# Attention and warp on one core: the warp stage's VectorE work divided anew among its steps

## The diff under test

The y hats (`y_diff` on VectorE, Abs and Relu on ScalarE) are made in four pieces of 3, 3, 3 and 4 steps instead of two of 6 and 7. ScalarE makes the first two and a half pieces at its steps 10 to 12, the rest at steps 0 and 2 of the unit that uses them. The two instructions that normalise the input leave `prep` and become `norm`, which runs at steps 11 and 12 of the unit before (for the unit two ahead). `prep` starts at step 2 instead of 0 and is dealt differently; the interpolation weights (`weights`) move from `prep`'s end to step 1 of the unit that uses them, `take_count` from step 0 to the end of the unit before, and `combine` takes two steps instead of three. TensorE's and ScalarE's parts move forward with that.

```diff
-        HIDDEN_AT, FLOW_AT, TRANSPOSES_AT, TURN_AT, COUNT_AT = 2, 3, 4, 6, STEPS_U - 1
-        RELU_AT, HATS_AT = 3, STEPS_U - 2
-        FINISH_AT = 7
-        PREP_QUOTA = (2, 0, 0, 0, 1, 2, 2, 1, 3, 2, 3, 2, 2) + (0,) * (STEPS_U - 13)
-        COMBINE_QUOTA = (1, 2, 2) + (0,) * (STEPS_U - 3)
+        HIDDEN_AT, FLOW_AT, TRANSPOSES_AT, TURN_AT, COUNT_AT = 0, 1, 3, 4, STEPS_U - 1
+        RELU_AT, FINISH_AT = 1, 6
+        PREP_QUOTA = (0, 0, 1, 1, 2, 2, 1, 2, 1, 1, 2, 2, 3)
+        COMBINE_QUOTA = (3, 2) + (0,) * (STEPS_U - 2)
+        NORM_AT = (STEPS_U - 2, STEPS_U - 1)
...
-        HY_PARTS = ((0, HALF), (HALF, STEPS_U))
+        HY_PARTS = ((0, 3), (3, 6), (6, 9), (9, STEPS_U))
...
+            def norm(b, pair, par, k):
+                m = b * UNITS + 2 * pair + k
+                tx = pair % TX
+                dve.wait_ge(w_loaded[2 * par + k], 16 * (b * (PAIRS // 2) + pair // 2 + 1))
+                mean, rstd = normalised(b, k, tx)
+                wait(dve, flow_done, m)
+                dve.tensor_tensor(w_u[:, :, :], w_in[:, 2 * par + k], mean, ALU.subtract).then_inc(w_u_centred, 1)
+                yield
+                dve.wait_ge(w_u_centred, m + 1)
+                dve.tensor_tensor(w_u[:, :, :], w_u[:, :, :], rstd, ALU.mult).then_inc(w_u_ready, 1)
+                yield
...
                 y_diff(0)
+                yield
+                y_diff(1)
                 ch.mark(dve.tensor_tensor(over[:, :, :, :], flo[:, :, :, :], at, ALU.is_gt))
...
-                y_diff(1)
+                y_diff(2)
...
+                y_diff(3)
                 dve.tensor_reduce(any_out[:, :], out_f[:, k].rearrange("p u h -> p (u h)"), X, ALU.add
...
+            def weights(k):
                 for dy, wy in enumerate((comp, frac)):
                     for dx, wx in enumerate((comp, frac)):
                         dve.tensor_tensor(wts[:, k, :, :, dy, dx], wy[:, :, 0, :], wx[:, :, 1, :], ALU.mult)
...
+                scaled = iter(()) if no_more else norm(b, pair + 1, 1 - par, k)
...
-                    if i == 0:
-                        take_count(m, k)
-                        if k == 0 and not (isinstance(pair, int) and pair + 2 >= PAIRS):
-                            offsets(b, pair + 2, par)
+                    if i == 0 and k == 0 and not (isinstance(pair, int) and pair + 2 >= PAIRS):
+                        offsets(b, pair + 2, par)
+                    if i == 1:
+                        weights(k)
...
+                    if i in NORM_AT:
+                        next(scaled, None)
+                if not last:
+                    take_count(m + 1, 1 - k)
                 add_up(STEPS_U - 1)
...
-                    if q == HATS_AT and not last:
-                        y_abs(b, then, k_then, 0)
-                    if q == HATS_AT + 1 and not last:
-                        y_relu(b, then, k_then, 0)
-                        y_abs(b, then, k_then, 1)
+                    if q in (0, 2):
+                        y_relu(b, pair, k, 2 + q // 2)
+                    if q == 0:
+                        y_abs(b, pair, k, 3)
+                    if not last:
+                        if q in (11, 12):
+                            y_relu(b, then, k_then, q - 11)
+                        if q in (10, 11, 12):
+                            y_abs(b, then, k_then, q - 10)
```

More of the change, by code:

```diff
@@ L75, in preact_attention_warp_kernel @@
     STEPS_U = WW // 2
-    HALF = STEPS_U // 2
     LEAD, SLOTS = 3, 4
@@ L317, in preact_attention_warp_kernel @@
         v_loaded = [sem(f"v_loaded{k}") for k in range(2)]
+        w_u_centred = sem("w_u_centred")
         w_u_ready = sem("w_u_ready")
@@ L370, in preact_attention_warp_kernel @@
         N_VSTORES = [3 * (H // VR // 2) + 3 * n for n in AGAINS]
-        ATT_LINKS, TABLE_LINKS, PREP_LINKS, STATS_LINKS = 8, 2, 22, (9, 5)
+        ATT_LINKS, TABLE_LINKS, PREP_LINKS, STATS_LINKS = 8, 2, 21, (9, 5)
         REFETCH_LINKS = 38 * UB
@@ L1068, in prep @@
                 ch = Chain(dve, warp_chain, m * PREP_LINKS)
[L1069 to L1073, removed]
                 dve.wait_ge(flow_done, m + 1)
@@ L1139, in prep @@
                 dve.tensor_copy(idx[:, k], idx_f[:, :, :]).then_inc(idx_ready, 1)
+                assert ch.n == PREP_LINKS, ch.n
+            def weights(k):
                 for dy, wy in enumerate((comp, frac)):
@@ L1142, in prep @@
                         dve.tensor_tensor(wts[:, k, :, :, dy, dx], wy[:, :, 0, :], wx[:, :, 1, :], ALU.mult)
-                    yield
-                assert ch.n == PREP_LINKS, ch.n
             def take_count(m, k):
@@ L1152, in warp_begin @@
                 find_centres(b)
+                for _ in norm(b, 0, 0, 0):
+                    pass
                 for _ in prep(b, 0, 0, 0):
+                    pass
+                take_count(b * UNITS, 0)
+                for _ in norm(b, 0, 0, 1):
                     pass
@@ L1175, in warp_unit @@
                 steps = iter(()) if last else prep(b, *after(pair, par, k))
+                no_more = isinstance(pair, int) and 2 * pair + k + 2 >= UNITS
+                scaled = iter(()) if no_more else norm(b, pair + 1, 1 - par, k)
                 ends = iter(()) if first else combine(b, prior[0], prior[2])
@@ L1184, in warp_unit @@
                 for i in range(STEPS_U):
-                    for part in (0, 1):
-                        if i == HY_PARTS[part][0]:
-                            dve.wait_ge(hy_ready, 2 * m + part + 1)
+                    for part, (lo, _) in enumerate(HY_PARTS):
+                        if i == lo:
+                            dve.wait_ge(hy_ready, len(HY_PARTS) * m + part + 1)
                     dve.wait_ge(window_done, m * STEPS_U + i + 1)
@@ L1583, in y_abs @@
                 m = b * UNITS + 2 * pair + k
-                act.wait_ge(hy_diff, 2 * m + part + 1)
+                act.wait_ge(hy_diff, len(HY_PARTS) * m + part + 1)
                 both = hats_y(k, part).rearrange("p e y -> p (e y)")
@@ L1589, in y_relu @@
                 m = b * UNITS + 2 * pair + k
-                act.wait_ge(hy_chain, 2 * m + part + 1)
+                act.wait_ge(hy_chain, len(HY_PARTS) * m + part + 1)
                 both = hats_y(k, part).rearrange("p e y -> p (e y)")
@@ L1600, in warp_begin @@
                     hats_x(b, 0, 0, 0, i)
-                for part in (0, 1):
+                for part in (0, 1, 2):
                     y_abs(b, 0, 0, part)
@@ L1640, in warp_unit @@
                     finish_hats(par, k, STEPS_U - 1)
-                else:
-                    y_relu(b, then, k_then, 1)
             def warp_end(b):
```

## The program it belongs to

```python
hmid = jax.nn.relu(_conv1x1(u, w_f1, b_f1))
flow = _conv1x1(hmid, w_f2, b_f2)
value = _conv1x1(u, w_v, b_v)
grid = _base_grid(H, W)[None] + flow      # per head: 32 heads of 4 channels
out = _periodic_bilinear(vh, grid)
...
x = x + _L1_conv_ref(_gn(x), ...)
```

## Where the time went without the edit

| what | before |
|---|---|
| time, median of 3 runs (lowest to highest) | 15722.98 us (15711.77 to 15764.98) |
| the profiled execution's own time | 15601.23 us |
| its span | 15599.4 us |
| TensorE products, busy | 13521.9 us (87%) |
| VectorE, busy | 11716.7 us (75%) |
| ScalarE, busy | 10149.5 us (65%) |
| GpSimd, busy | 6507.4 us (42%) |
| TensorE's granted clock, mean of the span | 0.848 |

### Profiler output for the unedited kernel

One profiled execution on the slowest core, in us unless ns is written; L12 is line 12 of the kernel. 1 busy time (PEld: TensorE's weight loads), 2 busy tenths in 40 slices (PEclk: granted clock), 3 DMA queues, 4 the chain that ended last, 5 costly groups with the idle time before them and its releaser, 6 DMA issues.

```text
span 15599.4 us, 295764 instructions
## 1 busy us (share of the span) xinstructions
PE 13521.9 (87%) x88040; PEld 11832.2 (76%) x89128; DVE 11716.7 (75%) x27890; ACT 10149.5 (65%) x15115; POOL 6507.4 (42%) x6527
## 2 busy tenths in 40 slices
PE   6999766999999999999599995779469999999999
PEld 5888566888888888888588884768358888888888
DVE  7777755877788878788877776568357888887888
ACT  3666412877787878788566662157357878787878
POOL 0000001655566656666400000046665666665666
PEclk9999855978798888888799996578677989887988
DMA  3111354222222222222311114632112222222222
GB/s 116 40 40 40 112 163 121 58 48 51 50 55 54 53 52 54 52 53 56 115 38 40 40 40 155 171 78 54 28 35 49 56 53 56 54 54 51 54 54 47
DMA packets 2188012, 1010.07 MB, mean 65 GB/s; under 512 B 1337680, under 2 KB 2160976, under 8 KB 2177744
## 3 DMA queue, kind: packets, MB, share of 16 engines
q1 hardware_dynamic: 1843408, 885.60, 20.3%
q0 software_dynamic: 203264, 51.59, 3.7%
q10 hardware_dynamic: 139264, 50.36, 1.2%
HBM read 716.19 MB, written 270.81 MB: 63 GB/s over the span
## 4 chain that ended last, share of the span: by engine, by line
PE 60%; DVE 21%; issue 10%; DMA 4%; SPq 2%; POOL 2%; DVEq 1%; ACT 0%; POOLq 0%; ACTq 0%
PE banks L1446 27%; DVE warped L1180 6%; PE banks L1433 6%; PE banks L1279 6%; DVE space L1192 4%; PE banks L1342 3%; PE banks L1291 3%; PE banks L1310 3%; PE banks L1333 3%; PE banks L1274 3%; PE bank L1376 2%; SPq L596 2%; DMA space<-x_scratch 2%; DVE space L1102 2%; DMA neighbour_table<-entries 2%
## 5 line engine op out<-in xcount | busy, mean ns | idle before, releaser
L778 POOL DMA_INDIRECT near<-neighbour_table,idx x6144 | 6256.6, 1018 | 8968.3 <-issue 6991.8
L1446 PEld LDWEIGHTS banks<-space 128*128 128x128 f32 x53248 | 7404.7, 216 | 1357.1 <-issue 884.0
L1446 PE MATMUL banks<-space 128*128 128x80 f32 x53248 | 7307.9, 297 | 610.6 <-DVE space L1192 526.0
L1612 ACT ACTIVATE space<-banks,cell 128x1024 f32<-128x1024 f32 x3328 | 3699.3, 1112 | 1945.0 <-PE banks L1433 1852.2
L1192 DVE TENSOR_TENSOR space<-banks,space 128x640 f32<-128x640 f32 x3328 | 2729.9, 820 | 2103.3 <-PE banks L1446 2030.3
L1621 ACT ACTIVATE space<-space 128x1024 f32<-128x1024 f32 x3328 | 3488.0, 1048 | 0.0
L1180 DVE TENSOR_REDUCE warped<-space 128x32 f32<-128x640 f32 x3328 | 2689.2, 808 | 0.0
L1433 PE MATMUL banks<-parts_of,selector 128*128 128x512 bf16 x5568 | 1978.9, 424 | 186.5 <-issue 126.4
L1530 ACT ACTIVATE space<-space,nmax 128x160 f32<-128x160 f32 x2048 | 857.3, 421 | 401.1 <-DVE nmax L915 374.5
L1433 PEld LDWEIGHTS banks<-parts_of,selector 128*128 128x128 bf16 x6656 | 690.3, 119 | 493.8 <-issue 448.0
L1353 PE MATMUL banks<-wv,space 128*128 128x128 f32 x2048 | 792.9, 491 | 272.0 <-DVE entries L992 261.5
(11 more groups left out here) (190 smaller groups left out, 14017.0 us busy)
## 6 DMA issues: line engine op xcount, KB each, us to landing
space<-window_table SPq DMA_DIRECT2D x3328, 96.0 KB
near<-neighbour_table,idx POOLq DMA_INDIRECT x6144
window_table<-space SPq DMA_DIRECT2D x40, 1664.0 KB, 14.5
space<-in_x SPq DMA_DIRECT2D x32, 2048.0 KB, 7.5
space<-in_x SPq DMA_DIRECT2D x256, 256.0 KB, 2.7
x_scratch<-space SPq DMA_DIRECT2D x256, 256.0 KB, 2.1
space<-x_scratch SPq DMA_DIRECT2D x32, 2048.0 KB, 7.3
space<-x_scratch SPq DMA_DIRECT2D x128, 512.0 KB, 3.5
```

Source lines behind the costliest of these rows:

```text
L778: pool.indirect_dma_start(near[:, k, u, h, :], None, tables[b], bass.IndirectOffsetOnAxis(idx[:, k, u, h:h + 1], 0)).then_inc(gathered[b][ ...
L1446: ins = nc.tensor.matmul(dst[:, u // 2, at:at + QR * CI], hats[:, j, u * P:(u + 1) * P], win_v[:, par, 2 * i + j, row:row + QR * CI], star ...
L1612: nc.scalar.activation(hats_of(par, k, i).rearrange("p j i -> p (j i)"), pair_bank[0][:, :, :].rearrange("p j i -> p (j i)"), ACT.Abs, bia ...
```

## Timing with the edit

The kernel now needs 3.9% less time.

The kernel after takes 15102.2 us (median of 4 runs, 15085.17 to 15113.96) against 15743.98 us (15711.77 to 15765.38) for the kernel before on the same chip: a ratio of 0.9614, 95% interval 0.9574 to 0.9654. The medians differ by 642 us, 2.5 us for each of the 256 units. The forecast was 14620 us in a range of 14150 to 15300: the direction held, the gain was 58% of the one forecast.

The account below looks back on a forecast made before the run. The prediction took TensorE, slowed by its clock, to bound the warp stage. A unit falling from 39.6 to 35.3 us saves 4.3 us x 256 units = 1100 us, giving 14620 us, range 14150 to 15300.

Parts of the forecast that it names:

- TensorE bounds the stage through its slow clock: Warp stage: TensorE busy 35.1 and 38.7 us a unit, about 31 at full clock, against VectorE's 32.
- TensorE's idle stretches would become short and the clock fall less often: Warp stage: moving VectorE's late burst to steps with slack shortens TensorE's idle time; not all clock falls go.
- some 16 us of work: Late in a unit, after TensorE's idle time: window products take 3.54 us instead of 1.91 until TensorE has worked that long.
- a unit would take 35.3 us, for 1100 us in all: Warp stage: 35.3 us a unit against a mean of 39.6, 4.3 us saved in each of 256 units.
- the way to slower: Unit's start: TensorE waits for scaled input, then hidden layer; clock falls every unit, 41.6 us each, 16230 us; slower 0.07.
- the 0.78 feared: Warp stage, slower case: granted clock if it falls in every unit, making a unit 41.6 us.
- the extra pieces add little, under 1 us a unit: Y hats: two more VectorE pieces and four more ScalarE instructions cost together under 1 us a unit.
- normalising a unit ahead would help: VectorE's late burst in a unit: normalising a unit ahead moves two of its steps to where there was slack; no separate size.

## Afterwards

### Why the prediction was right in direction and too high in gain

**Main cause of the measured outcome.** TensorE's products run faster because its clock is halved for a smaller share of the time: the mean granted clock in the warp stage rose from 0.85 to 0.94, and TensorE's busy time a unit fell from 36.9 to 34.0 us with the same products, while its idle time a unit rose from 2.7 to 3.0 us. In 4000 us of the warp stage the clock was at half in 55 stretches of 22.2 us in the mean before, and in 85 of 5.2 us after: more falls, each much shorter. Two things made them short, and the runs show both at work without giving each its share. First, VectorE's preparation starts earlier and is spread, so the waits of the window products for a free bank, late in a unit, shrank from 201.7 to 3.0 us in 4000; before, 44 of the 55 falls came behind them, and now the falls come at the unit's start (58) or behind idle time that occurs once in each pass of the loop (27). Second, the first-layer product (the one that makes `hmid`), a long one of 128 x 512 in f32, now stands at step 0, close behind the wait that sets off the fall, and the half clock ends soon after such a product. One more product of that length at step 0 of the kernel before, with nothing else changed, shortened the stretches to 11.9 us; there were 90 then, as the late waits stayed, and the time was the same (ratio 1.0023, interval 0.9996 to 1.005), although the product is 270 to 510 us of work by the durations of such a product.

**That TensorE bounds the stage through its slow clock** was right. With nine products that nothing reads put into TensorE's wait at the start of three units in four, the kernel after took 14790.85 us instead of 15102.2, with the clock at 0.98: more work, and a shorter time.

**That TensorE's idle stretches would become short and the clock fall less often** was wrong for the kernel as it stood. Idle time only moved, from waits of 1.26 us in the mean late in the unit to one of 2.26 us at its start, and the clock fell 85 times in 4000 us instead of 55. The falls became short instead, which the prediction had not foreseen: it read the clock's return as the end of some 16 us of work, and in the unit that it read the first-layer product stood at the end of those 16 us. So the direction came by a way that the prediction did not have, which is luck in part. Fewer falls came only when the first-layer product and what hangs on it stood one step later: 28 in 4000 us, all behind the idle time once in each pass.

**That a unit would take 35.3 us, for 1100 us in all,** was the term mis-sized: it took 37.0 us, for 642 us. The missing part is the wait of the first-layer product for the input that VectorE scales and for a flag that VectorE copies out of the product's bank. The prediction named that wait, gave it as the way to slower, and let it cost too little in its likeliest case. The fall behind it did come in 58 of the 81 units that had the wait, but at 5.2 us a fall the clock stayed at 0.94 and not at the 0.78 feared. With that product, its ReLU and the flow product one step later, and nothing else changed, the kernel took 14618.18 us and 35.1 us a unit.

**That the extra pieces add little, under 1 us a unit,** was a little low in size (0.3 us on VectorE and 0.8 on ScalarE, by the durations of the y hats before and after) and wrong in weight. With two pieces in place of four the kernel after took 14877.56 us, and its first-layer product waited 1.29 us at the unit's start instead of 2.26, which fits that the pieces stand late in the unit, where VectorE is already behind. Once the wait at the start was out of the way the sign turned: two pieces 14770.04 us (ratio to the kernel before 0.9448), four 14618.18 (0.9307). Four pieces put into the kernel before took 16310.88 us, since ScalarE then stood waiting for VectorE's first piece, 188.5 us in 4000, and held back the x hats and TensorE.

**That normalising a unit ahead would help** was not borne out. With two pieces and the first-layer product at step 1, the kernel took 14770.04 us with the normalisation a unit ahead and 14736.08 us with it back in the unit before use. With that product at step 0 this was not run.

### What to carry to other kernels

When an engine's clock depends on what it did just before, ask of a change not only how long the engine waits but where the waits stand and what it does next: here the idle time of a unit rose from 2.7 to 3.0 us and the unit still took 2.6 us less, after most of that time had moved in front of a long product. And when a consumer is moved forward, look at its producer's backlog at that moment, not at the mean load: one step of distance between VectorE's last work and the product that needs it was worth 484 us (15102.2 against 14618.18, on different chips; ratios to the kernel before 0.9614 and 0.9307).

### What the runs showed of the hardware

The clock came back after a long product. Twenty slow stretches were followed instruction by instruction, in windows of half a microsecond, over the kernels before and after and five of the variants; each time the clock was at full speed again within 3 us of the end of a 128 x 512 product in f32 (the first-layer product, the flow product behind it, or the added one). Ahead of that the kernel before had worked on its 80-column window products and on `x_part` for some 20 us (4077.41 to 4098.05 us below, with two pauses of under 0.5 us) without a return. Over 3000 to 7000 us of all nine kernels, each of 478 slow stretches ended within 3.1 us of the end of such an f32 product. A stretch of the kernel before, its clock at half from 4078.0 to 4101.5 us:

```profile
4077.41 3.34 PE L1446 MATMUL banks<-space 128*128 128x80 f32 x16 [1.54 <-DVE space L1192]
...
4090.53 3.54 PE L1446 MATMUL banks<-space 128*128 128x80 f32 x16
...
4098.05 1.99 PE L1376 MATMUL bank<-w_u,wf 128*128 128x512 f32 x2
4099.83 1.06 PE L1433 MATMUL banks<-parts_of,selector 128*128 128x512 bf16 x2
4100.69 2.38 PE L1446 MATMUL banks<-space 128*128 128x80 f32 x16
4102.91 1.06 PE L1397 MATMUL bank<-hmid,posw 128*128 128x512 f32 x2
```

The window products take 3.54 us up to the first-layer product; those behind it take 2.38, across the change of clock. At full clock they take 1.91, so half clock made them 1.85 times as long, and a 128 x 512 product 1.88 times (1.99 against 1.06). The products of `x_part`, 512 columns in bf16, ran in the same stretch and brought no return. What it is in the f32 product that ends the half clock, its length or its type, no run here separates. The Trainium skill's page "TensorE: Matmul & The Clock Gate", section "A second HAM failure mode: psum-queue depth-cycling", tells of a kernel whose products cycle through PSUM banks and whose short idle times make the clock swing between its two levels at a cost in throughput; this case agrees, with 0.50 and 1.00 in turn and 28% of 760 us under 0.75 before, 11% after.

The length of one wait doesn't tell by itself whether the clock falls. In the kernel after, of the 81 waits at a unit's start between 3000 and 7000 us, a fall followed 50 of the 54 that lasted 2.28 us or more and 8 of the 27 of 1.96 to 2.10 us. In the kernel before, falls followed waits of no more than 1.54 us late in a unit. Why that is so stays open, as do the 3.3 us that TensorE idles once in each pass of the loop.
